# Gate, up and down products of a mixture of 16 experts from scaled fp16 halves in place of fp32r halves

## The edit

The halves of the slots, of the gate, up and down weights and of the hidden values become fp16 in place of fp32r; the three products of each sum stay. So that fp16's range holds them, each is multiplied by a power of two: the largest absolute value of each expert's weights is taken over all partitions (a reduction on VectorE, a store to DRAM, a load broadcast to all partitions, and a row of small operations on VectorE), the factors go into the copies and subtractions that make the halves, and gelu and the output addition multiply them out again. The order on ScalarE and VectorE within a chunk changes: slot halves and the combine addition come before the high and low half of the hidden values. Down weights are split in chunk 0 and no longer in chunks 1 and 2, and are loaded earlier; half of the gate and up weights' low parts are made ahead of the output additions. The maxima of the first pair are taken in the last steps of attention, for which its weights are loaded there once more into tiles that are free by then.

```diff
-        "wgu_h": [sb(f"wgu_h{e}", [P, 2, 2, F], F32R) for e in range(2)],
-        "wgu_l": [sb(f"wgu_l{e}", [P, 2, 2, F], F32R) for e in range(2)],
+        "wgu_h": [sb(f"wgu_h{e}", [P, 2, 2, F], F16) for e in range(2)],
+        "wgu_l": [sb(f"wgu_l{e}", [P, 2, 2, F], F16) for e in range(2)],
...
-        "slot_h": [sb(f"slot_h{i}", [P, 2, 2, BH, SL], F32R) for i in range(2)],
-        "slot_l": [sb(f"slot_l{i}", [P, 2, 2, BH, SL], F32R) for i in range(2)],
+        "slot_h": [sb(f"slot_h{i}", [P, 2, 2, BH, SL], F16) for i in range(2)],
+        "slot_l": [sb(f"slot_l{i}", [P, 2, 2, BH, SL], F16) for i in range(2)],
...
-    wd_h = [sb(f"wd_h{e}", [P, FC, D], F32R) for e in range(2)]
-    wd_l = [sb(f"wd_l{e}", [P, FC, D], F32R) for e in range(2)]
+    wd_h = [sb(f"wd_h{e}", [P, FC, D], F16) for e in range(2)]
+    wd_l = [sb(f"wd_l{e}", [P, FC, D], F16) for e in range(2)]
...
-    hid_h, hid_l = sb("hid_h", [P, FC, ROWS], F32R), sb("hid_l", [P, FC, ROWS], F32R)
+    hid_h, hid_l = sb("hid_h", [P, FC, ROWS], F16), sb("hid_l", [P, FC, ROWS], F16)
...
 def weights_hi(nc, act, keep, e, pair):
     act.wait_ge(keep["wgu_in"][e], 32 * pair + 32)
-    nc.scalar.activation(keep["wgu_h"][e][:], keep["wgu"][e][:], ACT.Copy).then_inc(keep["wh_ready"][e], 1)
+    act.wait_ge(keep["scale_step"], SCALE_STEPS * pair + W_SCALE_STEP)
+    nc.scalar.activation(keep["wgu_h"][e][:], keep["wgu"][e][:], ACT.Copy,
+                         scale=keep["w_scale"][:, bass.ds(2 * pair + e, 1)]).then_inc(keep["wh_ready"][e], 1)
...
+def max_of(nc, out, src, done):
+    nc.vector.tensor_reduce(out, src, AX.X, ALU.max, apply_absolute_value=True).then_inc(done, 1)
...
+def share_hidden(eng, keep, pair):
+    eng.wait_ge(keep["hidden_top"], 3 * pair + 3)
+    eng.dma_start(keep["hidden_dram"].rearrange("(p j) -> p j", p=P), keep["max_hidden"][:]).then_inc(keep["hidden_moved"], 16)
+    eng.wait_ge(keep["hidden_moved"], 32 * pair + 16)
+    eng.dma_start(keep["all_hidden"][:, 0:4 * P], keep["hidden_dram"].partition_broadcast(P)).then_inc(keep["hidden_moved"], 16)
...
+def hidden_scales(nc, dve, keep, pair):
+    dve.wait_ge(keep["hidden_moved"], 32 * pair + 32)
+    nc.vector.tensor_reduce(top[:, 0:4], keep["all_hidden"][:].rearrange("q (p j) -> q j p", j=4), AX.X, ALU.max).then_inc(step, 1)
+    made(1)
+    nc.vector.tensor_tensor(power.bitcast(I32), top[:, 0:2].bitcast(I32), bits, ALU.bitwise_and).then_inc(step, 1)
...
+    nc.vector.tensor_scalar(w_scale, over, 2.0 ** (FP16_TOP - 2), None, ALU.mult).then_inc(step, 1)
+    nc.vector.tensor_scalar(un_gate, power, 2.0 ** (1 - FP16_TOP), inv_x, ALU.mult, ALU.mult).then_inc(step, 1)
...
@@ VectorE, attention, last steps
+                    max_hidden_bias(nc, dve, keep, 0)
+                    dve.wait_ge(first_in[0], 64)
+                    for e in range(2):
+                        max_of(nc, keep["max_hidden"][:, e:e + 1], x_full[:, BH * e:BH * e + BH, :].rearrange("p b d -> p (b d)"), keep["hidden_top"])
+                if t == B - 1 and s == AT["att"] + 1:
+                    dve.wait_ge(first_in[1], 32)
+                    for e in range(2):
+                        max_of(nc, keep["max_down"][:, e:e + 1], slot[:, FC * e:FC * e + FC, :].rearrange("p c d -> p (c d)"), keep["down_top"])
+                if t == B - 1 and s == AT["attT_out"] + 1:
+                    hidden_scales(nc, dve, keep, 0)
...
@@ VectorE, routing, last step
-            if t == B:
-                weights_lo(nc, dve, keep, 1, 0)
...
@@ VectorE, experts
-                        dve.wait_ge(hidh_ready, FC * u + c + 1)
-                        nc.vector.tensor_tensor(hid_l[:, c, :], gate[c % 2][:], hid_h[:, c, :].bitcast(F32), ALU.subtract).then_inc(hidl_ready, 1)
-                        if h == 0 and c == 2:
-                            nc.vector.tensor_tensor(wd_l[e][:], wd[e][:], wd_h[e][:].bitcast(F32), ALU.subtract).then_inc(wdl_ready[e], 1)
                         r = 2 * e + c // 2
                         if c % 2 == 0 and nxt:
                             slots_lo(hs + 1, 1 - h, r)
                         if c % 2 == 1 and prev:
                             combine_add(hs - 1, 1 - h, r, first)
+                        dve.wait_ge(hidh_ready, FC * u + c + 1)
+                        nc.vector.scalar_tensor_tensor(hid_l[:, c, :], gate[c % 2][:], keep["hid_scale"][:, bass.ds(ex, 1)], hid_h[:, c, :],
+                                                       ALU.mult, ALU.subtract).then_inc(hidl_ready, 1)
+                        if h == 0 and c == 0:
+                            nc.vector.scalar_tensor_tensor(wd_l[e][:], wd[e][:], keep["d_scale"][:, bass.ds(ex, 1)], wd_h[e][:],
+                                                           ALU.mult, ALU.subtract).then_inc(wdl_ready[e], 1)
+                    if h == 0 and e == 0:
+                        weights_lo(nc, dve, keep, 1, pair)
+                    if h == 1 and e == 1 and not last:
+                        weights_lo(nc, dve, keep, 0, pair + 1)
+                    if h == 1 and e == 0 and not last:
+                        hidden_scales(nc, dve, keep, pair + 1)
                     for g in range(2):
...
+                            if h == 0 and e == 0 and g == 1:
+                                max_gate_up(nc, dve, keep, 0, pair + 1)
+                            if h == 0 and e == 1 and g == 0:
+                                max_gate_up(nc, dve, keep, 1, pair + 1)
+                            if h == 0 and e == 1 and g == 1:
+                                max_hidden_bias(nc, dve, keep, pair + 1)
+                                max_down(nc, dve, keep, 0, pair + 1)
+                            if h == 1 and e == 0 and g == 1:
+                                max_down(nc, dve, keep, 1, pair + 1)
+                            if h == 1 and e == 1 and g == 1:
+                                down_scales(nc, dve, keep, pair + 1)
```

More of the change, by code:

```diff
@@ L12 @@
 F16 = mybir.dt.float16
+I32 = mybir.dt.int32
 P = 128
@@ L96 @@
 FC = F // P
+EXPONENT = 0x7F800000
+FP16_TOP = 15
+SMALLEST = 2.0 ** -40
+HIDDEN_STEPS, DOWN_STEPS, W_SCALE_STEP = 11, 5, 6
+SCALE_STEPS = HIDDEN_STEPS + DOWN_STEPS
 def bg_col(t, pair, e, c):
@@ L147, in attention_phase @@
     bo, bo_v = sb("bo", [N, D], F32), sb("bo_v", [N, D], F32)
-    mask_in, mask_f = sb("mask_in", [B, S], F32), sb("mask_f", [B, S], F32)
+    p_f = [sb(f"p_f{i}", [KC, HH, N], F32) for i in range(NHALF)]
+    mask_in, mask_f = (p_f[i][0:B].rearrange("b h n -> b (h n)")[:, 0:S] for i in range(2))
+    one_rows = p_f[2][0:2]
     mask_p = sb("mask_p", [B, 2, SW], F32R)
@@ L350, in step @@
                 store_queries(b, t)
+            if t == B - 3:
+                load_hidden_bias(sp, a, keep)
+                sp.wait_ge(dev_ready, B)
+                sp.wait_ge(base_ready, 4)
+                for e in range(2):
+                    for i, n in enumerate(("Wg", "Wu")):
+                        half = x_full[:, BH * e + 4 * i:BH * e + 4 * i + 4, :].rearrange("p b d -> p (b d)")
+                        sp.dma_start(half.rearrange("p (c f) -> p c f", c=2), a[n][e].rearrange("(c p) f -> p c f", p=P)).then_inc(first_in[0], 16)
+            if t == B - 2:
+                sp.wait_ge(seT_done, SC // 2)
+                for e in range(2):
+                    sp.dma_start(slot[:, FC * e:FC * e + FC, :], a["Wd"][e].rearrange("(c p) d -> p c d", p=P)).then_inc(first_in[1], 16)
+            if t == B - 1:
+                share_hidden(sp, keep, 0)
+                share_down(sp, keep, 0)
         steps(sp, step)
@@ new lines, in norm_scaled @@
+        def norm_scaled():
+            top = keep["norm_top"]
+            mg, mb, norm, power, over, s_x, inv_x, n256 = (top[:, i:i + 1] for i in range(8))
+            bits = keep["exponent"][:, 0:1]
+            dve.wait_ge(norm_in, 32)
+            dve.wait_ge(keep["ident_set"], 5)
+            nc.vector.tensor_reduce(mg, keep["norm_g"][:], AX.X, ALU.max, apply_absolute_value=True).then_inc(norm_step, 1)
+            nc.vector.tensor_reduce(mb, keep["norm_b"][:], AX.X, ALU.max, apply_absolute_value=True).then_inc(norm_step, 1)
+            dve.wait_ge(norm_step, 2)
+            nc.vector.scalar_tensor_tensor(norm, mg, SMALLEST, mb, ALU.max, ALU.add).then_inc(norm_step, 1)
+            dve.wait_ge(norm_step, 3)
+            nc.vector.tensor_tensor(power.bitcast(I32), norm.bitcast(I32), bits, ALU.bitwise_and).then_inc(norm_step, 1)
+            dve.wait_ge(norm_step, 4)
+            nc.vector.tensor_tensor(over.bitcast(I32), power.bitcast(I32), bits, ALU.bitwise_xor).then_inc(norm_step, 1)
+            dve.wait_ge(norm_step, 5)
+            nc.vector.tensor_scalar(s_x, over, 2.0 ** (FP16_TOP - 6), None, ALU.mult).then_inc(norm_step, 1)
+            nc.vector.tensor_scalar(inv_x, power, 2.0 ** (5 - FP16_TOP), None, ALU.mult).then_inc(norm_step, 1)
+            nc.vector.tensor_scalar(n256, norm, 256.0, None, ALU.mult).then_inc(norm_step, 1)
+            dve.wait_ge(norm_step, 8)
```

(100 more changed lines are left out.)

248 lines of the change are left out of this document (149 added, 99 removed).

## What the kernel has to compute

```python
x = x + attention(_layernorm(x), ctx_1024, ctx_1024, mask, ...)        # 16 heads of 16
x = x + ffn(_layernorm(x), ...)

def ffn(x, ...):
    x = _layernorm(x, norm_g, norm_b)
    se = _layernorm(slot_embeds, slot_g, slot_b) * scale
    logits = einsum('bnd,esd->bnes', x, se)
    dispatch = softmax(logits, axis=1)
    combine = softmax(logits.reshape(b, n, -1), axis=-1)
    slots = einsum('bnd,bnes->besd', x, dispatch)
    gate = gelu(einsum('besd,edf->besf', slots, Wg) + bg)
    up = einsum('besd,edf->besf', slots, Wu) + bu
    eout = einsum('besf,efo->beso', gate * up, Wd) + bd
    return einsum('bns,bso->bno', combine, eout)
```

## The kernel as it stood

| what | before |
|---|---|
| median of 3 runs | 1158.82 us |
| the profiled execution's own time | 1161.87 us |
| span of its profile | 1160.1 us |
| mean granted TensorE clock | 0.969 |
| TensorE busy, matmul | 1064.4 us (92%) |
| TensorE busy, weight load | 866.5 us (75%) |
| VectorE busy | 700.1 us (60%) |
| ScalarE busy | 575.6 us (50%) |
| GpSimd busy | 332.3 us (29%) |
| chain that ended last: down, gate, up | 16%, 15%, 15% of the span |

### Profiler output for the unedited kernel

How to read it: one execution, slowest core, us unless ns; L and a number is a source line. 1 busy time by engine, 2 the same in 40 slices (tenths; PEclk the granted TensorE clock), 3 DMA queues, 4 the chain that set the end, 5 groups by cost and what they waited for, 6 DMA issues and landing times.

```text
span 1160.1 us, 22281 instructions
## 1 busy us (share of the span) xinstructions
PE 1064.4 (92%) x7216; PEld 866.5 (75%) x7216; DVE 700.1 (60%) x1247; ACT 575.6 (50%) x1084; POOL 332.3 (29%) x348
## 2 busy tenths in 40 slices
PE   4788989999887887789999999999999999999997
PEld 3566767777653444478888888888888888888885
DVE  4556767777646888444555555655655555556544
ACT  1367768787665787733433343433424334333421
POOL 5258767676674434210010100100100100100000
PEclk8789999999998999789999999999999999999998
DMA  7858777787603544432142232432331331422122
GB/s 198 179 122 152 159 136 168 154 159 157 109 2 110 138 102 110 116 130 65 42 132 76 58 115 77 114 103 68 113 93 41 113 93 41 131 75 56 44 59 82
DMA packets 115080, 121.52 MB, mean 105 GB/s; under 512 B 46632, under 2 KB 105444, under 8 KB 115028
## 3 DMA queue, kind: packets, MB, share of 16 engines
q1 hardware_dynamic: 100908, 79.07, 30.8%
q0 software_dynamic: 10960, 40.67, 11.5%
q10 hardware_dynamic: 3160, 1.11, 0.6%
HBM read 73.87 MB, written 29.93 MB: 89 GB/s over the span
## 4 chain that ended last, share of the span: by engine, by line
PE 55%; DVE 1%; issue 1%; ACT 0%; DVEq 0%; ACTq 0%
PE down L1591 16%; PE gate L1551 15%; PE up L1551 15%; PE mix L1531 5%; PE mix L1524 4%; DVE gate_sb L1442 0%; ACT hid_h L1502 0%; DVE hid_l L1447 0%; DVE wd_l L1453 0%; DVE x L1427 0%; ACT gate_sb L1498 0%; DVE slot_l L1418 0%; DVEq L1645 0%; DVEq L1441 0%; DVEq L1424 0%
## 5 line engine op out<-in xcount | busy, mean ns | idle before, releaser
L1498 ACT ACTIVATE gate_sb<-gate,bgu 128x512 f32<-128x512 f32 x128 | 88.1, 689 | 222.3 <-PE gate L1551 207.7
L402 POOL TENSOR_TENSOR p_l<-p_f,p_h 121x800 f16<-121x800 f32 (+1 forms) x96 | 163.5, 1718 | 76.6 <-ACT p_h L652 75.9
L1502 ACT ACTIVATE hid_h<-gate_sb 128x512 fp32r<-128x512 f32 x128 | 80.9, 632 | 178.0 <-DVE gate_sb L1442 178.0
L1442 DVE SCALAR_TENSOR_TENSOR gate_sb<-up,bgu,gate_sb 128x512 f32<-128x512 f32 x128 | 95.9, 749 | 103.1 <-PE up L1551 101.3
L486 DVE TENSOR_REDUCE head_max<-at_rows 100x2 f32<-100x722 f32 x124 | 112.9, 910 | 70.5 <-PE at_rows L730 68.7
L1591 PE MATMUL down<-wd_h,hid_h 128*128 128x256 f32 x512 | 150.9, 295 | 0.7 <-DVE hid_l L1447 0.7
L1447 DVE TENSOR_TENSOR hid_l<-gate_sb,hid_h 128x512 fp32r<-128x512 f32 x128 | 88.6, 692 | 93.6 <-ACT hid_h L1502 93.6
L1591 PE MATMUL down<-wd_l,hid_h 128*128 128x256 f32 x512 | 145.0, 283 | 0.0
L1591 PE MATMUL down<-wd_h,hid_l 128*128 128x256 f32 x512 | 144.9, 283 | 0.0
L1275 POOL DMA_DIRECT2D wd<-in_Wd x16 | 12.3, 766 | 320.8 <-DVE eo L1465 300.4
L1591 PEld LDWEIGHTS down<-wd_h,hid_h 128*128 128x128 f32 x512 | 98.1, 192 | 3.4 <-issue 1.0
(11 more groups left out here) (167 smaller groups left out, 2269.1 us busy)
## 6 DMA issues: line engine op xcount, KB each, us to landing
eo_pair<-eo SPq DMA_DIRECT2D x128, 128.0 KB, 2.4
k_parts<-kq_n SPq DMA_DIRECT2D x16, 724.0 KB, 3.7
kt<-k_parts SPq DMA_DIRECT2D x32, 362.0 KB
wgu<-in_Wg POOLq DMA_DIRECT2D x16, 512.0 KB, 6.2
wgu<-in_Wu POOLq DMA_DIRECT2D x16, 512.0 KB, 6.9
wd<-in_Wd POOLq DMA_DIRECT2D x16, 512.0 KB, 5.2
combine<-combT SPq DMA_DIRECT2D x16, 400.0 KB, 4.2
dispatch<-dispT SPq DMA_DIRECT2D x16, 400.0 KB
```

What stands on the lines that cost most here:

```text
L402: nc.gpsimd.tensor_tensor(p_l[i][0:kn, :, 0:N], p_f[i][0:kn], p_h[i][0:kn, :, 0:N], ALU.subtract).then_inc(p_low, 1)
L1442: nc.vector.scalar_tensor_tensor(gate[c % 2][:], up_ps[c % 2][:], bu_col(bgu, pair, e, c), gate[c % 2][:], ALU.add, ALU.mult).then_inc(hid ...
L1498: nc.scalar.activation(gate[c % 2][:], gate_ps[c % 2][:], ACT.Gelu, bias=bg_col(bgu, pair, e, c)).then_inc(gelu_ready, 1)
L1502: nc.scalar.activation(hid_h[:, c, :], gate[c % 2][:], ACT.Copy).then_inc(hidh_ready, 1)
```

## Measured

The kernel now needs 2.7% less time.

The changed kernel takes 1125.91 us (median of 4 runs, 1123.83 to 1128.22) and the kernel before 1158.16 us on the same chip: a ratio of 0.9725 with a 95% interval of 0.9705 to 0.9745, 32 us less. The spans of the two profiled executions are 1160.1 and 1126.5 us, 33.6 us apart.

The account below looks back on a forecast made before the run. The prediction took TensorE to bound the expert stage: 1158.8 us less 31 us for cheaper expert products, plus 3 us for the delayed low half and 3.5 us in attention's end, makes 1134 us, range 1110 to 1164 us.

Parts of the forecast that it names:

- Gate and up products: Expert stage, TensorE: fp16 brings each of 1536 products from 231 to 218 ns, 13 ns less, 20 us together.
- Down products: Expert stage, TensorE: fp16 brings each of 1536 products from 119 to 112 ns, 7 ns less, 11 us together.
- Low half of the last chunk: Expert stage: the last chunk's low half now stands behind the combine addition, costing 0.1 us a unit, 3 us in all.
- VectorE has room: Expert stage: VectorE, busy 45.36 of 80 us, takes about 10 us more for four units; little reaches TensorE.
- Attention's end: End of attention: some 10 us of maxima and scales join a draining pipeline, 3 to 4 us on the path.
- The strongest way to the other side: Expert products: excess belongs to columns, 0.44 ns each, not type; added work alone makes about 1166 us; slower had chance 0.23.

## Looking back

### Why the prediction was right

The prediction was 1134 us, in a range of 1110 to 1164 us, and the kernel takes 1125.91 us, against 1158.16 us before. Of the 8 us between forecast and result, about 5 us are a gain of the down products that was put too low and 3.5 us a cost in attention that cannot be seen.

**The cause.** TensorE bounds the expert stage, and a product of fp16 halves takes it less time than one of fp32r halves. With nothing changed but the types of the halves the kernel took 1126.02 us beside 1160.74 us, and the expert stage, from the first to the last chunk's first gate product, fell from 638.4 to 602.1 us. The whole change has 604.9 us there.

**Gate and up products: right.** Forecast were 13 ns less for each of 1536, 20 us. With these halves alone put back to fp32r the kernel took 1145.65 us, and the stage was 20.0 us longer. The 13 ns came out although the forecast of 218 ns was 2 ns too high: the products take 216 ns, and the fp32r ones 229 to 231 ns.

**Down products: mis-sized.** The prediction took 5 ns over the columns from attention's short fp16 products of 49 columns and forecast 112 ns, 7 ns less, 11 us. They take 109 ns, 2 ns over their columns, and gave 16.3 us. The 16.3 us are what 36.3 us for all types leave when the 20.0 us are taken off. The distance of 25 ns between 49-column products was no measure of the excess of a long one.

**Low half of the last chunk: right in size, wrong in cause.** Forecast was a wait of 0.1 us a unit, 3 us, because the low half was moved behind the combine addition. With the types alone the stage is 2.8 us shorter than with the whole change, so size and sign fit, but by luck: with the addition put back behind the low half the stop stayed, and the kernel took 1147.6 us. The rows of the changed kernel show what TensorE waits for (timeline, end of one unit):

```profile
860.69 0.75 DVE L1638 SCALAR_TENSOR_TENSOR gate_sb<-up,bu_s,gate_sb 128x512 f32<-128x512 f32 x1 [0.45 <-PE up L1776]
...
861.56 0.88 DVE L1620 SCALAR_TENSOR_TENSOR x<-mix,rz,x 100x256 f32<-100x256 f32 x2
861.59 0.72 ACT L1732 ACTIVATE hid_h<-gate_sb,hid_scale 128x512 f16<-128x512 f32 x1 [1.29 <-DVE gate_sb L1638]
...
862.51 0.75 DVE L1650 SCALAR_TENSOR_TENSOR hid_l<-gate_sb,hid_scale,hid_h 128x512 f16<-128x512 f32 x1
...
863.21 0.27 PE L1816 MATMUL down<-wd_h,hid_l 128*128 128x256 f16 x1
...
863.40 0.27 PE L1816 MATMUL down<-wd_h,hid_h 128*128 128x256 f16 x1
```

ScalarE's high half runs from 861.59 to 862.31 us beside the addition, which so costs the low half nearly nothing. The low half ends at 863.26 us and the next down product starts at 863.40 us, 0.19 us after the one before, where 0.11 us is the undisturbed distance. The work on the path got longer (the high half 718 ns in place of 632, the low half 752 in place of 692), and the 18 down products that hide it now pass sooner. The largest stop is in the first unit, where ScalarE splits the second expert's weights ahead of a gelu:

```profile
512.53 1.99 ACT L1342 ACTIVATE wgu_h<-wgu,w_scale 128x2048 f16<-128x2048 f32 x1
...
514.42 0.77 ACT L1715 ACTIVATE gate_sb<-gate,bgu,un_gate 128x512 f32<-128x512 f32 x1
...
517.03 0.75 DVE L1650 SCALAR_TENSOR_TENSOR hid_l<-gate_sb,hid_scale,hid_h 128x512 f16<-128x512 f32 x1 [0.99 <-ACT hid_h L1732]
...
517.93 0.27 PE L1816 MATMUL down<-wd_h,hid_h 128*128 128x256 f16 x1 [1.98 <-DVE hid_l L1650]
```

**VectorE has room: right, but only in the new order.** The prediction took VectorE's idle 35 us of 80 as enough for the maxima and scales, about 10 us for four units. A maximum over 2048 elements took 2.28 us, as priced, and VectorE's busy time in 80 us rose by 15.1 us, with longer low halves and a little more of the work in the same stretch. But idle time of VectorE says little of when its results are there: with the combine addition alone back in its old place TensorE waited up to 0.99 us for a bank of the mixing products, and the stage rose by 19.9 us to 624.8 us. The longest of these waits has no maximum and no scale step for more than 20 us before it; the long ones stand in the units that split down weights in chunk 0, which points to the new place of that split, though no run moved it alone. With the types alone the old order left the stage at 602.1 us, so the reordering is not where the gain comes from; it keeps the gain beside the rest of the change. The prediction had counted it as a cost.

**Attention's end: no cost to be seen.** Forecast were 3.5 us for the maxima and scales in its last steps. VectorE spends 4.47 us on two of them and 2.34 us on two more there, but the last output product of attention starts at 355.5, 352.5 and 354.4 us in three profiles with this work and at 353.4, 356.1 and 351.0 us in three without: 354.1 and 353.5 us on average, with a spread between profiles of 5 us. The first gate product starts at 499.1 and 499.5 us on average. So nothing of it can be told from the spread.

**The strongest way to the other side: half of its reason was true.** It held that the excess goes by the column and that fp16 then saves nothing. In a run that gave some products 256 in place of 512 moving columns, fp32r products came to 119 ns in place of 230. Read as a line, about half of the excess over the columns at 2.4 GHz then goes by the column (0.43 ns a column, where 2.4 GHz makes 0.417), roughly, as 1 ns in the 119 shifts it; but fp16 products, with 216 and 109 ns, lose that part too.

The sum as measured in the stage: 20.0 us from gate and up and 16.3 us from down, less 2.8 us for the rest of the change, 33.5 us, and nothing outside it that stands clear of the spread.

### What to carry to other kernels

Where products of split float halves keep TensorE busy without a gap, measure the distance between starts and compare it with the columns at the granted clock. Here most of the excess went with the operand type (17 ns of 230 with fp32r, 2 or 3 ns of 216 with fp16), and a change of type took it away in every product. When a change adds work to the other engines or moves it, look at the order in which they do it: an engine with idle time can still make TensorE wait for one result. Take the excess from products of the length in question, not from short ones.

### What the runs showed of the hardware

At a granted clock of 1.00 (2.4 GHz) an fp32r product of 512 columns took 230 ns and one of 256 columns 119 ns, where the same products in fp16 took 216 and 109 ns. The Trainium skill, on its page "TensorE: Matmul & The Clock Gate", section "Step-by-step: what each phase is for", gives a back-to-back gap of the columns plus about 2.5 ns, 216 ns for 512; this case agrees for fp16 and not for fp32r.

Recorded weight loads of down fell from 192 to 98 ns (medians), but halving the weight columns left the fp32r products 230 ns apart, with their loads recorded at 135 ns in place of 188, so it is not shown that the shorter load gives the gain. The same page of the Trainium skill, section "Weight-path perf modes — Fast Weight Load (FWL) and DoubleRow", says that loads of 128 weights in types other than fp32 go faster, measured at about twice; the records agree with that factor, if fp32r counts as fp32 there, which the page does not say.
